# A two-layer gated attention and expert kernel: the second layer's weight split on ScalarE and GpSimd, its rounds begun at half step 260

**Profile.** How to read it: one execution, slowest core, us unless ns; L and a number is a source line. 1 busy time by engine, 2 the same in 40 slices (tenths; PEclk the granted TensorE clock), 3 DMA queues, 4 the chain that set the end, 5 groups by cost and what they waited for, 6 DMA issues and landing times. The chain is left out here.

```text
span 854.8 us, 30113 instructions
## 1 busy us (share of the span) xinstructions
PE 775.1 (91%) x11511; PEld 722.5 (85%) x11511; DVE 687.9 (80%) x2385; ACT 596.3 (70%) x1298; POOL 580.0 (68%) x617
## 2 busy tenths in 40 slices
PE   3457689999999999999999999999999999888886
PEld 2335579999999999989999999999999999777875
DVE  4765778888888888888888888888888886898973
ACT  3376768778787878777787878787877773454442
POOL 4374638787979797969788888888888664222321
PEclk9555689999999999999999999999999999999999
DMA  7689998879899888888997978797888764110002
GB/s 235 184 181 245 238 214 187 142 142 159 147 157 151 152 161 145 152 142 160 152 170 131 173 137 177 126 173 147 149 146 166 121 110 128 51 63 14 26 5 96
DMA packets 319540, 122.99 MB, mean 144 GB/s; under 512 B 274716, under 2 KB 312612, under 8 KB 319396
## 3 DMA queue, kind: packets, MB, share of 16 engines
q1 hardware_dynamic: 318656, 120.53, 73.0%
q10 hardware_dynamic: 740, 0.54, 0.3%
HBM read 45.53 MB, written 8.39 MB: 63 GB/s over the span
## 5 line engine op out<-in xcount | busy, mean ns | idle before, releaser
L592 POOL TENSOR_TENSOR p_parts<-p,p_parts 128x512 f16<-128x512 f32 x256 | 296.6, 1158 | 111.2 <-ACT p_parts L707 99.2
L849 PE MATMUL psG<-xT,w_gu 128*128 128x128 f16 x3072 | 193.5, 220 | 7.4 <-DVE th_ga_h L1287 7.0
L584 POOL TENSOR_TENSOR hp_lo<-th_ga_h,hp_hi 128x512 f16<-128x512 f32 x136 | 157.6, 1159 | 57.3 <-ACT hp_hi L729 54.0
L849 PE MATMUL psU<-xT,w_gu 128*128 128x128 f16 x3072 | 193.4, 220 | 1.4 <-DVE th_ga_h L1295 1.3
L849 PEld LDWEIGHTS psG<-xT,w_gu 128*128 128x128 f16 x3072 | 176.4, 98 | 12.0 <-DVE th_ga_h L1287 9.9
L849 PE MATMUL psY<-w_dn,hp_hi 128*128 128x256 f16 x1024 | 181.7, 273 | 0.8 <-POOL hp_lo L584 0.8
L849 PEld LDWEIGHTS psU<-xT,w_gu 128*128 128x128 f16 x3072 | 176.7, 98 | 3.1 <-DVE th_ga_h L1295 2.6
L707 ACT ACTIVATE p_parts<-p 128x512 f16<-128x512 f32 x256 | 160.5, 627 | 6.5 <-DMA p_turn<-p_parts 5.7
L1211 DVE CUSTOM_DVE_ANT_0 ps<-ps,mask_in 128x256 f32<-128x256 f32 x256 | 104.2, 448 | 57.1 <-PE ps L849 56.6
L849 PE MATMUL psY<-w_dn,hp_lo 128*128 128x256 f16 x512 | 139.5, 273 | 0.0
L699 ACT ACTIVATE p<-psT,exp_bias 128x256 f32<-128x256 f32 x256 | 107.3, 472 | 41.1 <-DVE exp_bias L1215 33.4
(11 more groups left out here) (180 smaller groups left out, 1093.5 us busy)
## 6 DMA issues: line engine op xcount, KB each, us to landing
mask_in<-in_mask_Bx2048x_ff SPq DMA_DIRECT2D x32, 256.0 KB, 3.2
part_scratch<-parts SPq DMA_DIRECT2D x16, 384.0 KB, 4.0
q_stack<-part_scratch SPq DMA_DIRECT2D x62, 96.0 KB
k_stack<-part_scratch SPq DMA_DIRECT2D x62, 96.0 KB
stage<-in_L_ffn_gate_w SPq DMA_DIRECT2D x8, 512.0 KB, 4.9
stage<-in_L_ffn_up_w SPq DMA_DIRECT2D x8, 512.0 KB, 4.6
stage<-in_L_ffn_down_w SPq DMA_DIRECT2D x8, 512.0 KB, 4.8
p_turn<-p_parts SPq DMA_TRANSPOSE x256, 3.7
```

Source lines behind the costliest of these rows:

```text
L584: pool.tensor_tensor(hp_lo[:, u % 2, :], hb32[:, u % 2, :], hp_hi[:, u % 2, :], ALU.subtract).then_inc(s["h_split"], 1)
L592: pool.tensor_tensor(p_parts[:, g % 4, 1, :, :], p32[:, g % 2, :, :], p_parts[:, g % 4, 0, :, :], ALU.subtract).then_inc(s["plo_done"], 1)
L849: return pe.matmul(out_, lhsT, rhs, start=start, stop=stop, skip_group_check=shares_bank)
```

**Timings so far.**

- time, median of 3 runs: 853.85 us (850.92 to 854.37)
- profiled execution: its own time, its span: 856.54 us, 854.8 us
- TensorE matmul busy: 775.1 us (91%)
- VectorE busy: 687.9 us (80%)
- ScalarE busy: 596.3 us (70%)
- GpSimd busy: 580.0 us (68%)
- mean granted TensorE clock: 0.952

**Task.**

```python
x = x + tanh(g_xattn[0]) * L0_xattn(layernorm(x), ctx)         # 8 heads, 256 x 256 scores per batch
x = x + tanh(g_ffn[0])   * L0_ffn(layernorm(x))                # router with top-p, 8 experts, 512 inner
x = x + tanh(g_xattn[1]) * L1_xattn(layernorm(x), ctx, mask)   # scores = x ctx^T / 16, softmax, times ctx
x = x + tanh(g_ffn[1])   * L1_ffn(layernorm(x))                # 4 experts by position, 256 inner

def L1_ffn(x, gate_up_proj, down_proj):    # (4, 256, 512), (4, 256, 256)
    x4 = x.reshape(B, G, E, H)
    gate, up = split(einsum('bgeh,ehd->bged', x4, gate_up_proj))
    return einsum('bgei,eih->bgeh', silu(gate) * up, down_proj).reshape(B, N, H)
```

**Modification.** The second layer's weights are first scaled by 64 in place, in float32, by ScalarE, which then copies them to the high part without a scale. GpSimd subtracts the high part from the scaled weights, in two pieces in two successive half steps, in place of VectorE's fused multiply and subtract. The rounds begin at half step 261 for the first and 264 for the second, in place of 264 and 268, and every later one four earlier. The late units from the fifth on move forward by two to four half steps, and the output groups by up to four; the loads that open the second layer are issued one step earlier. VectorE's late_masks moves from two half steps ahead of a round to its half step 1.

```diff
@@ -60,9 +60,9 @@
 W_APART = W_AHEAD + 8 * FIRST + 2
 TAIL_STEP = B + 1
 N_PAST = N_UNITS + 2 * (ROUNDS // 2)
-LATE_SLOTS = [N_UNITS + at for at in (0, 1, 2, 3, 5, 6, 9, 10)]
-Y_OUT_AT = [8 * TAIL_STEP + at for at in (26, 33, 37, 44)]
-Y_TURN_AT = [8 * TAIL_STEP + at for at in (32, 36, 38, 45)]
+LATE_SLOTS = [N_UNITS + at for at in (0, 1, 2, 3, 4, 5, 7, 8)]
+Y_OUT_AT = [8 * TAIL_STEP + at for at in (26, 30, 34, 40)]
+Y_TURN_AT = [8 * TAIL_STEP + at for at in (28, 32, 35, 41)]
 VC = 3 * DH + 1
 EPS = 1e-5
 LAST_STEP = TAIL_STEP + 5
@@ -143,7 +143,7 @@
             pv_evac on_ready onT_ready xn2_ready xn2T_ready xt_hi xt_split router_done
             logits_done route_exp w_ready gate_ready up_ready tanh_done
             gate_used up_used h_hi h_split down_done dve_step pool_step
-            d0_loaded d1_loaded dw_hi dw_split xt3_done ctxT_done sc_done sc_masked
+            d0_loaded d1_loaded dw_scaled dw_hi dw_split xt3_done ctxT_done sc_done sc_masked
             c_exp pT_ready pT_done read_done xn4T xn4_hi xn4_split cx0_loaded cx1_loaded
             d_yevac d_yT d_out xn3_ready xn4_ready xn3T cxT ln3_in ln4_in pow3_done pow4_done out0_stored out1_stored
             mask_m_loaded bd_ready""".split()
@@ -311,7 +311,7 @@
         def late_base(t):
 
 
-            return 8 * TAIL_STEP + 4 * t
+            return 8 * TAIL_STEP + (4 * t - 4 if t else -3)
 
         def late_at(n, i):
 
@@ -462,7 +462,7 @@
                             store_out(2 * out_group + tt)
                     if (n, i) in ((TAIL_STEP, 4), (TAIL_STEP + 1, 0)):
                         load_late_weights(n - TAIL_STEP + 2)
-                if n == TAIL_STEP - 2:
+                if n == TAIL_STEP - 3:
                     open_late()
                     for t in range(2):
                         load_late_ctx(t)
@@ -598,6 +598,12 @@
                 pool.tensor_tensor(crs[:, kind, :], cve[:, kind, :], minus_half[:, 0:2], ALU.pow
                                    ).then_inc(s[f"pow{3 + kind}_done"], 1)
 
+            def late_w_low(e, piece):
+
+                (src, dst), (_, high) = late_weight(e, 1)[piece], late_weight(e, 0)[piece]
+                pool.wait_ge(s["dw_hi"], 4 * e + 2 * piece + 2)
+                pool.tensor_tensor(dst, src, high, ALU.subtract).then_inc(s["dw_split"], 2)
+
             def weigh_pv(n):
 
                 b2 = n % 2
@@ -627,6 +633,10 @@
                             late_pow(t, 1)
                         if r == -2:
                             late_pow(t, 0)
+                    for piece in range(2):
+                        e = late_cut_at(n, i - piece) if i >= piece else late_cut_at(n - 1, i + 8 - piece)
+                        if e is not None:
+                            late_w_low(e, piece)
                     if (n % 2, i) == (1, 7) and q + 2 < NPAIR:
                         cut_qk(q + 2, 0)
                     if n % 2 == 0 and n and i < 3 and q + 1 < NPAIR:
@@ -778,8 +788,11 @@
             def late_w_high(e):
 
                 act.wait_ge(s[f"d{e % 2}_loaded"], 32 * (e // 2 + 1))
-                for src, dst in late_weight(e, 0):
-                    act.activation(dst, src, ACT.Copy, scale=W_SCALE).then_inc(s["dw_hi"], 2)
+                for src, _ in late_weight(e, 0):
+                    act.activation(src, src, ACT.Copy, scale=W_SCALE).then_inc(s["dw_scaled"], 1)
+                for piece, (src, dst) in enumerate(late_weight(e, 0)):
+                    act.wait_ge(s["dw_scaled"], 2 * e + piece + 1)
+                    act.activation(dst, src, ACT.Copy).then_inc(s["dw_hi"], 2)
 
             def late_y_out(k):
 
@@ -1330,13 +1343,6 @@
                 w_low(w // 6, w % 6 // 2, w % 2)
             dve.wait_ge(s["consts_ready"], 5)
 
-            def late_w_low(e):
-
-                dve.wait_ge(s["dw_hi"], 4 * e + 4)
-                for (src, dst), (_, high) in zip(late_weight(e, 1), late_weight(e, 0)):
-                    dve.scalar_tensor_tensor(out=dst, in0=src, scalar=W_SCALE, in1=high,
-                                             op0=ALU.mult, op1=ALU.subtract).then_inc(s["dw_split"], 2)
-
             def late_stats(t, kind):
 
                 if kind == 0:
@@ -1453,6 +1459,7 @@
                     for t, r in late_at(n, i):
                         if r == -2:
                             late_stats(t, 0)
+                        elif r == 1:
                             late_masks(t)
                         elif r == -1:
                             late_norm(t, 0)
@@ -1468,8 +1475,6 @@
                     e = late_cut_at(n, i)
                     if e == 0:
                         st.link(dve.tensor_scalar(dy_gate[:, :], gates[:, 3:4], 1.0 / W_SCALE, None, ALU.mult))
-                    if e is not None:
-                        late_w_low(e)
 
             for n in steps:
                 step(n)
```

**After the run.** Run time stayed within half a per cent, down by 0.34%.

| | before | after |
|---|---|---|
| time, median of 22 runs each | 853.86 us (850.62 to 856.56) | 851.41 us (846.02 to 854.87) |
| profiled execution: its own time, its span | 856.54 us, 854.8 us | 852.18 us, 850.4 us |
| ratio to before, 95% interval | | 0.9966 (0.9955 to 0.9977) |

The change makes the kernel faster by 2.4 us. 845.0 us was predicted, with a range from 838.5 to 851.0 us; the median lies 0.4 us above it.

A forecast was written before the change was run, and what follows sets the result against it. TensorE was taken to bound until about 730 us, then VectorE in the second layer's rounds. About -6 us (low parts), -5 us (earlier rounds, closer units) and +2 us (stalls) gave -9 us: 845.0 us, range 838.5 to 851.0.

The forecast's parts named there:

- VectorE bounds in the rounds: Second layer's rounds, 775:790: VectorE busy 13.66 us against TensorE's 12.85, so every half step waits for VectorE.
- The low parts come off VectorE, about 6 of 7.6 us become time: Weight subtractions in the rounds: 1.90 us per expert, 7.6 for four, leave VectorE; about -6 us, TensorE's 12.85 becoming the floor.
- Neither ends last: Second layer's weights: ScalarE's scaling (under half load) and GpSimd's subtractions (about 14 us, mostly idle) would not finish last.
- About 5 us for the earlier rounds: Rounds moved earlier: some 8 us of VectorE work enters a stretch with 4.7 us spare, late units follow closer; about -5 us.
- +2 us of new stalls: First round's last turn waits for the last logits, and tanh waits behind a ScalarE burst; +2 us together.
- The other stall: Second part of the +2 us: the tanh waits behind a ScalarE burst of 3.3 us.
- TensorE soon bounds again: In the rounds, TensorE's work is unchanged, so its 12.85 us per 15 us becomes the floor once VectorE is relieved.

**Why the prediction was wrong.**

**The cause.** The change took 7.6 us of weight subtractions off VectorE and gave them to GpSimd, and VectorE got it all back as standing. Some of its instructions do not run beside a GpSimd subtraction but stand until it ends, and the profile books that as their duration. With the whole change the instruction that makes valid (a round's gate per row, two columns) took up to 2.03 us in place of 0.22, and a pair of xn (a round's normalised input) 2.40 us in place of about 1.56. From 700 us on, against the same kernel with the weights' part undone, valid cost 7.3 us in place of 2.1, xn 21.4 in place of 18.8, and gt (a comparison in the router) 1.1 in place of 0.2: 8.7 us more. A part of these is behind hp_lo, GpSimd's old subtraction for the units' activations, which the new ones ahead of it in the queue make late. The two kernels took 851.4 and 851.6 us: what the change gains is the gain of its early rounds.

Runs with the same work on every engine show that it is the place of the subtractions in time. With the weights' part alone the kernel took 858.4 us, 4.5 us more than before; with GpSimd's order changed and a wait that holds the large subtraction back until VectorE has made valid and cr (valid over the sum of exponentials), it took 851.7 us. With the whole change the new order alone gave 851.1 us, and the order with the wait 847.4 us. And with the large subtraction cut in two, the longest valid halved, from 2.03 to 1.00 us. In the faster runs TensorE's waits and its slow clock at the second layer's first expert unit went too, and no run parts these from VectorE's standing.

Kept apart, the move does gain. With the early rounds and hp_lo moved out of xn's way the kernel took 845.9 us, and with the weights' move, both pieces held back, on top of it 841.8 us: 4 us for the 7.6.

The Trainium skill, page "SBUF — State Buffer", section "Who interferes with whom", states the rule: VectorE and GpSimd share one pair of SBUF ports, held for a whole instruction; tensor_scalar can take it, and an instruction with two operands in SBUF contends with a GpSimd instruction that reads SBUF. The trace agrees for valid (2.03 us), xn (1.24 us for one in place of 0.40), cr (0.94 us) and gt (1.13 us), and for x_res, which reads one of its operands from PSUM and kept 0.47 us when it started inside a subtraction. The same section of the Trainium skill says that whoever issues first goes first, and the kernel with the large subtraction cut in two agrees: valid and cr each ended with the half that was running. Where it has the ports held for the whole instruction, GpSimd's power of two columns differs, and the measurement decides: gt started 0.11 us into one of 0.70 us and took 0.23 us, in the kernel of 847.4 us.

Point by point:

- **"VectorE bounds in the rounds": right.** Before the change, at 775:790, it was busy 13.66 us against TensorE's 12.85, and with the early rounds alone a round still took 14.1 us.
- **"The low parts come off VectorE, about 6 of 7.6 us become time": this step failed.** It priced the subtraction on GpSimd rightly (3.3 us per expert, 3.5 forecast) and asked only whether GpSimd had room. It did not ask which VectorE instructions run beside it. The rows of before held the hint: xn at 771.50 us took 1.56 us for two where it took 0.73 us elsewhere, and GpSimd's hp_lo ran from 771.44 to 772.60 us. Even with valid and cr clear of the new subtractions, the move by itself gave 2.3 us in place of 6 (851.7 us), since VectorE then idled 3.0 us more for GpSimd's power (which the norm needs), and xn and cve, the instruction that feeds that power, took 2.2 us more.
- **"Neither ends last" (ScalarE, GpSimd): wrong, too.** The last small piece stood in GpSimd's queue behind a power that waited for VectorE, and the second layer's first expert unit waits for all pieces. TensorE stood 3.55 us there, some 2.2 of them for VectorE's gate product in any case and 1.3 for the piece. Its clock then fell from 2.4 to 1.2 GHz, 24 matmuls took 2.72 us in place of 1.51, and 1.9 us more were lost. Reordering GpSimd's queue alone did not repair this (851.1 us), since the unit still waited 2.93 us for VectorE.
- **"About 5 us for the earlier rounds": sign right, size wrong.** With them alone the kernel took 851.6 us, 2.2 us less than before. From the second layer's first expert unit to the end it is 58.9 us in place of 69.2; of these 10.3 us, 3.9 come from packing these units closer. But from the gate matmuls of half step 256 to that unit it is 88.6 us in place of 80.7. The forecast set 8 us of VectorE work against 4.7 us of spare time and priced the rest at nothing. VectorE took in 3.4 (its busy time at 700:715 and 715:730 rose from 8.53 and 10.34 to 10.01 and 12.29 us), and the rest went on a VectorE that bounds.
- **"+2 us of new stalls": open.** TensorE did wait 1.89 us for the last logits; with the early rounds alone and the first of them one half step later the wait was gone and the kernel took 851.8 us in place of 851.6. So the wait was no cost of its own there, though in two other kernels with early rounds (854.8 and 845.9 us) the clock fell behind it to 0.89 at 730:745. The other stall came, too: with the whole change the tanh stood 1.0 to 1.9 us behind each of ScalarE's four bursts. It stood as long in the kernel of 841.8 us, and no run takes the burst away, so its price is not known.
- **"TensorE soon bounds again": wrong for this kernel.** At 775:790 it was busy 10.66 us against VectorE's 14.16; it is the busier of the two only when the subtractions are kept apart (13.84 against 13.10, 841.8 us), and it still idles 1.2 us in 15 there.

Open: the parts do not add (4.5 - 2.2 gives +2.3 us, measured -2.4). With the early rounds alone the profiled run shows the clock at 0.77 at 745:760, behind a wait of 2.42 us, which the whole change does not show there; from the gate matmuls of half step 268 to those of 272 it takes 18.8 us, with the whole change 14.5. That is near the difference in size, but it is not the clock alone: with the first round one half step later the clock was 0.89 there, and the same stretch took 18.4 us. No run holds the clock fixed, so the cause stays open.

**What to carry to other kernels.**

Before work is moved from VectorE to GpSimd, list the VectorE instructions that will run beside it and look for the same form in the trace standing beside GpSimd: a two-column instruction of 2 us is such a one, and its time is booked as busy. If the move is worth making, give GpSimd a wait that starts it where VectorE runs statistics or reads PSUM; here that, with GpSimd's order changed, turned 851.4 into 847.4 us, and into 841.8 when the small piece and hp_lo were held back too. Look for old collisions first: the reordering of hp_lo alone, in the kernel before, gave 851.5 us, as much as the whole change. And look at what a queue's head waits for before anything that the next stage needs is put behind it.

**What the runs showed of the hardware.**

- What a VectorE instruction costs beside a GpSimd subtraction does not depend on its own size: 2 columns took 2.03 us, 256 columns 1.24 us, each until GpSimd's instruction ended or up to 0.15 us longer. tensor_scalar from SBUF to SBUF and tensor_tensor on two SBUF operands stood; bn_stats (0.89 us for two), the reciprocal (0.17 us, started inside a running subtraction) and products that read PSUM (0.47 to 0.69 us) did not.
- Not every GpSimd instruction holds VectorE up: gt, which took 1.13 us beside a subtraction, took 0.23 us when it started 0.11 us into a power of two columns of 0.70 us (GpSimd's spans are rough).
- TensorE's granted clock fell behind some of its waits of 1.9 to 3.6 us and not behind all. After 3.55 us, after 3.13 us and after one wait of 2.93 us the next 24 matmuls took 2.48 to 2.72 us, after 3.22 us 1.80 us; after another wait of 2.93 us, in the same run as the first, they took 1.51 us, as they did after the 1.39 us of the kernel before. So a wait's cost there is not given by its own length.
